# Oscillator scan: three stages' q in PSUM, one VectorE update for tanh and scan, ScalarE copies of q1 and q2

### Which function is being tuned?

```python
def _derivative(q, p, drive, coupling, bias):
    i_couple = jnp.tanh(q) @ coupling.T
    dq = q - q ** 3 / 3.0 - p + drive + i_couple + bias
    dp = EPSILON * (q + ALPHA - BETA * p)
    return (dq, dp)

def _rk4_step(q, p, drive, coupling, bias):
    dq1, dp1 = _derivative(q, p, drive, coupling, bias)
    dq2, dp2 = _derivative(q + 0.5 * DT * dq1, p + 0.5 * DT * dp1, drive, coupling, bias)
    dq3, dp3 = _derivative(q + 0.5 * DT * dq2, p + 0.5 * DT * dp2, drive, coupling, bias)
    dq4, dp4 = _derivative(q + DT * dq3, p + DT * dp3, drive, coupling, bias)
    q_next = q + DT / 6.0 * (dq1 + 2 * dq2 + 2 * dq3 + dq4)
    p_next = p + DT / 6.0 * (dp1 + 2 * dp2 + 2 * dp3 + dp4)
    q_next = jnp.clip(q_next, -CLAMP, CLAMP)
    p_next = jnp.clip(p_next, -CLAMP, CLAMP)
    return (q_next, p_next)
```

### What does the change do?

The places of stages 1 to 3 stand in two PSUM banks (stages 1 and 3 in one, 2 in the other), and so does the q of stage 3 that the next step's tanh reads (`opening_q`). `state` still writes them with one instruction; in stage 3 a second one writes `last_q` in SBUF. Tanh and the scan read PSUM. GpSimd and `third` need q1 and q2 in SBUF, so ScalarE copies them right behind the tanh, and the scans of stages 1 and 2 wait for the copy. The constants at the even places are set by six memsets of VectorE instead of two of GpSimd. The FFN's gate, up and down results move into the banks of the GRU's gates. The scan always stands behind tanh's rest on VectorE; before, it stood ahead of it in odd slots that had no other wide work. Its core:

```diff
-        FIELD_BANK, RZ_BANK, N_BANK, GATE_BANK, UP_BANK = 0, 2, 4, 6, 7
...
+        FIELD_BANK, RZ_BANK, N_BANK, Q_BANK = 0, 2, 4, 6
+        def gate_ps(tile):
+            return ps[:, RZ_BANK + tile % 2, 0:FC * N].rearrange("p (c n) -> p c n", c=FC)
...
+        def places(i):
+            return ps[:, Q_BANK + i % 2, i // 2 * W * STEPS:(i // 2 + 1) * W * STEPS].rearrange("p (w s) -> p w s", s=STEPS)
+        opening_q = ps[:, Q_BANK, 3 * W * STEPS:3 * W * STEPS + W]
...
@@ GpSimd, osc
-                    pool.wait_ge(state_ready, 4 * t + 1)
+                    pool.wait_ge(copied, 2 * t + 1)
                     TT(run[:], pair(t, 1), pair(t, 0), ALU.subtract).then_inc(run_ready, 1)
...
@@ ScalarE, osc
-                q = last_q[:] if i == 0 and t > 0 else q_record(t, i)[:, :, AT_H]
+                q = places(i)[:, :, AT_H] if i else opening_q if t > 0 else first[:, row(0), 1, :, AT_H]
                 nc.scalar.activation(th[:], q, ACT.Tanh).then_inc(tanh_ready, 1)
+                if i in (1, 2):
+                    if t > 0 and i == 1:
+                        act.wait_ge(third_ready, t)
+                    nc.scalar.activation(later[:, t % 2 * 3 + i - 1, 1, :, AT_H], q, ACT.Copy).then_inc(copied, 1)
...
@@ TensorE, gate_up and inputs
-                if tile > 0:
-                    pe.wait_ge(added_ready, tile)
+                if tile > 1:
+                    pe.wait_ge(h_ready, (tile - 1) * TILE)
...
-                if tile > 1:
-                    pe.wait_ge(h_ready, (tile - 1) * TILE)
+                pe.wait_ge(added_ready, tile + 1)
...
@@ VectorE
+            for i in range(1, 4):
+                nc.vector.memset(places(i)[:, :, 0:4:2], 0.0).then_inc(constants_ready, 1)
+                nc.vector.memset(places(i)[:, :, 4:8:2], 1.0).then_inc(constants_ready, 1)
...
             def polynomials(t, i):
+                if i in (1, 2):
+                    dve.wait_ge(copied, 2 * t + i)
...
                 nc.vector.tensor_tensor_scan(
-                    h_record(t, i + 1).rearrange("p w s -> p (w s)"), q_record(t, i).rearrange("p w s -> p (w s)"),
+                    h_record(t, i + 1).rearrange("p w s -> p (w s)"),
+                    (places(i) if i else first[:, row(t), 1]).rearrange("p w s -> p (w s)"),
                     terms_of(t, i).rearrange("p w s -> p (w s)"), 0.0, M, AD).then_inc(sum_ready, 1)
...
                 if i == 3:
-                    STT(out=last_q[:], in0=field(t, i), scalar=A[i], in1=total, op0=M, op1=AD).then_inc(state_ready, 1)
+                    STT(out=opening_q, in0=field(t, i), scalar=A[i], in1=total, op0=M, op1=AD).then_inc(state_ready, 1)
+                    STT(out=last_q[:], in0=field(t, i), scalar=A[i], in1=total, op0=M, op1=AD).then_inc(last_ready, 1)
                 else:
                     spread = [P, W, STEPS // 2]
-                    STT(out=q_record(t, i + 1)[:, :, 1:STEPS:2], in0=field(t, i).unsqueeze(2).broadcast_to(spread),
+                    STT(out=places(i + 1)[:, :, 1:STEPS:2], in0=field(t, i).unsqueeze(2).broadcast_to(spread),
                         scalar=A[i], in1=total.unsqueeze(2).broadcast_to(spread), op0=M, op1=AD).then_inc(state_ready, 1)
...
-                dve.wait_ge(state_ready, 4 * t + 2)
+                dve.wait_ge(copied, 2 * t + 2)
                 dve.wait_ge(run_third_ready, t + 1)
                 STT(out=third_pair[:], in0=pair(t, 2), scalar=2.0 / 3, in1=run_third[:], op0=M,
...
-                        if i % 2 and not wide:
-                            polynomials(now, i)
                         tanh_rest(now, i)
                     if t >= 0 and i == 2:
                         reset(t)
                     if now < S:
-                        if i % 2 == 0 or wide:
-                            polynomials(now, i)
+                        polynomials(now, i)
```

More of the change, by code:

```diff
@@ L1117, in issue @@
     def issue(slot):
-        found = ahead[0] <= slot
         while ahead[0] <= slot:
@@ L1121, in issue @@
             ahead[0] = next(instructions, math.inf)
-        return found
     return issue
@@ L1198, in scan_stage, with up_ps, down_ps @@
         ps = ctx.enter_context(nc.psum_tensor("s_ps", [P, 8, 512], F32))
-        FIELD_BANK, RZ_BANK, N_BANK, GATE_BANK, UP_BANK = 0, 2, 4, 6, 7
-        gate_ps, up_ps = (ps[:, b, 0:FC * N].rearrange("p (c n) -> p c n", c=FC) for b in (GATE_BANK, UP_BANK))
-        down_ps = ps[:, GATE_BANK, 0:2 * N].rearrange("p (c n) -> p c n", c=2)
+        FIELD_BANK, RZ_BANK, N_BANK, Q_BANK = 0, 2, 4, 6
+        def gate_ps(tile):
+            return ps[:, RZ_BANK + tile % 2, 0:FC * N].rearrange("p (c n) -> p c n", c=FC)
+        def up_ps(tile):
+            return ps[:, N_BANK + tile % 2, 0:FC * N].rearrange("p (c n) -> p c n", c=FC)
+        def down_ps(tile):
+            return ps[:, N_BANK + tile % 2, 0:2 * N].rearrange("p (c n) -> p c n", c=2)
+        def places(i):
+            return ps[:, Q_BANK + i % 2, i // 2 * W * STEPS:(i // 2 + 1) * W * STEPS].rearrange("p (w s) -> p w s", s=STEPS)
+        opening_q = ps[:, Q_BANK, 3 * W * STEPS:3 * W * STEPS + W]
         def pair(t, i):
@@ L1210, in h_record @@
             return first[:, row(t), 0] if i == 0 else fourth[:] if i == 4 else later[:, t % 2 * 3 + i - 1, 0]
-        def q_record(t, i):
-            return first[:, row(t), 1] if i == 0 else later[:, t % 2 * 3 + i - 1, 1]
         def terms_of(t, i):
@@ L1230, in scan_stage @@
         sum_ready, places_ready = sem("r_sum_ready"), sem("r_places_ready")
+        constants_ready, copied, last_ready = sem("r_constants_ready"), sem("r_copied"), sem("r_last_ready")
         run_ready, run_third_ready, third_ready = sem("r_run_ready"), sem("r_run_third_ready"), sem("r_third_ready")
@@ L1246, in scan_stage @@
         block = ctx.enter_context(nc.Block())
-        PREP, PLACES = 6, 5 + 2 * len(A)
+        PREP, PLACES = 6, 3 + 2 * len(A)
         w_f, magic = tiles["g_w_f"], magic_of(last)
@@ L1374, in _ @@
             pool.memset(first[:, :, 1, :, 4:8:2], 1.0).then_inc(places_ready, 1)
-            pool.memset(later[:, :, 1, :, 0:4:2], 0.0).then_inc(places_ready, 1)
-            pool.memset(later[:, :, 1, :, 4:8:2], 1.0).then_inc(places_ready, 1)
             for i, a in enumerate(A):
@@ L1487, in fill @@
                 if group > 0:
-                    pe.wait_ge(state_ready, 4 * FILL_STEPS * group)
+                    pe.wait_ge(last_ready, FILL_STEPS * group)
                 pe.wait_ge(drive_ready, 4 * (group * FILL_STEPS // DRIVE_STEPS) + 4)
@@ L1504, in osc @@
                 pe.wait_ge(tanh_ready, 4 * t + i + 1)
+                if i == 0 and t > 0:
+                    pe.wait_ge(last_ready, t)
                 for n in range(2):
@@ L1578, in gate_up @@
             def gate_up(tile):
-                if tile > 0:
-                    pe.wait_ge(added_ready, tile)
+                if tile > 1:
+                    pe.wait_ge(h_ready, (tile - 1) * TILE)
                 pe.wait_ge(a_ready, tile + 1)
-                for w, out, signal in ((gate_w, gate_ps, gate_done), (up_w, up_ps, up_done)):
+                for w, out, signal in ((gate_w, gate_ps(tile), gate_done), (up_w, up_ps(tile), up_done)):
                     if w is up_w:
@@ L1600, in down @@
                 pe.wait_ge(fuse_ready, tile + 1)
+                out = down_ps(tile)
                 for x in (f_hi, f_mid):
@@ L1605, in down @@
                         for c in range(FC):
-                            mm = nc.tensor.matmul(down_ps[:, n], down_w[:, c, n * P:(n + 1) * P], x[:, c, :],
+                            mm = nc.tensor.matmul(out[:, n], down_w[:, c, n * P:(n + 1) * P], x[:, c, :],
                                                   start=n == 0 and c == 0 and x is f_hi, stop=True,
@@ L1703, in polynomials @@
             def polynomials(t, i):
+                if i in (1, 2):
+                    dve.wait_ge(copied, 2 * t + i)
                 if i:
                     dve.wait_ge(state_ready, 4 * t + i)
+                    if t == 0:
+                        dve.wait_ge(constants_ready, 6)
                 elif t:
@@ L1721, in state @@
                 if i == 3:
-                    STT(out=last_q[:], in0=field(t, i), scalar=A[i], in1=total, op0=M, op1=AD).then_inc(state_ready, 1)
+                    STT(out=opening_q, in0=field(t, i), scalar=A[i], in1=total, op0=M, op1=AD).then_inc(state_ready, 1)
+                    STT(out=last_q[:], in0=field(t, i), scalar=A[i], in1=total, op0=M, op1=AD).then_inc(last_ready, 1)
                 else:
                     spread = [P, W, STEPS // 2]
-                    STT(out=q_record(t, i + 1)[:, :, 1:STEPS:2], in0=field(t, i).unsqueeze(2).broadcast_to(spread),
+                    STT(out=places(i + 1)[:, :, 1:STEPS:2], in0=field(t, i).unsqueeze(2).broadcast_to(spread),
                         scalar=A[i], in1=total.unsqueeze(2).broadcast_to(spread), op0=M, op1=AD).then_inc(state_ready, 1)
             def clipped_q(t):
```

(19 more changed lines are left out.)

### What did one profiled run look like?

The page is one execution under the profiler, slowest core; times in us unless marked ns, Lnnn a source line. Parts: engine busy times, 40 slices in busy tenths (PEclk is TensorE's granted clock), DMA queues, the critical chain, the costliest instruction groups (busy, mean ns, idle before and its releaser), DMA issues.

```text
span 697.2 us, 40786 instructions; the slowest of 8 cores (694.0 to 697.2 us)
## 1 busy us (share of the span) xinstructions
PE 599.6 (86%) x16006; PEld 521.3 (75%) x16006; DVE 515.9 (74%) x3352; ACT 232.6 (33%) x1122; POOL 347.8 (50%) x1372
## 2 busy tenths in 40 slices
PE   7899764688989889988888899999999988988773
PEld 3346543588888888888888889899999888888661
DVE  4564757878888877887777787777777899886745
ACT  2455242223535234423222334332233323332211
POOL 4579794544545444554444454445445455452310
PEclk9999855555555555555555555555555555555557
DMA  6940000000000000000000000000000000000000
GB/s 160 303 145 3 0 2 2 2 5 5 5 5 3 5 5 5 5 4 5 4 4 5 5 5 5 4 5 5 5 5 5 5 5 4 5 5 12 1 1 8
DMA packets 4724, 13.40 MB, mean 19 GB/s; under 512 B 946, under 2 KB 2290, under 8 KB 4404
## 3 DMA queue, kind: packets, MB, share of 16 engines
q1 hardware_dynamic: 4384, 10.60, 5.2%
q10 hardware_dynamic: 148, 0.20, 0.1%
HBM read 10.54 MB, written 0.26 MB: 15 GB/s over the span
## 4 chain that ended last, share of the span: by engine, by line
PE 60%; DVE 11%; ACT 7%; issue 5%; POOL 0%; DVEq 0%; POOLq 0%; ACTq 0%
PE s_ps L1501 28%; PE s_ps L1520 11%; ACT r_th L1399 6%; PE s_ps L1590 5%; PE s_ps L1629 4%; DVE r_later L1725 4%; PE s_ps L1606 2%; PE s_ps L2169 2%; DVE r_last_q L1722 2%; PE s_ps L1491 1%; PE s_ps L2122 1%; PE s_ps L2207 1%; ACT c_n L1464 1%; PE s_ps L1619 1%; PE s_ps L2148 1%
## 5 line engine op out<-in xcount | busy, mean ns | idle before, releaser
L1501 PE MATMUL s_ps<-r_th,w_c_mid 128*128 128x2 bf16 x2048 | 176.9, 170 | 45.5 <-ACT r_th L1399 45.0
L1501 PEld LDWEIGHTS s_ps<-r_th,w_c_mid 128*128 128x128 bf16 x2048 | 135.9, 104 | 72.5 <-ACT r_th L1399 65.7
L1501 PE MATMUL s_ps<-r_th,w_c_hi 128*128 128x2 bf16 x2048 | 166.7, 165 | 0.0
L1520 PE MATMUL s_ps<-hidden,w_hh_hi 128*128 128x2 bf16 x1536 | 145.5, 165 | 3.3 <-DVE hidden L1751 3.3
L1520 PE MATMUL s_ps<-hidden,w_hh_mid 128*128 128x2 bf16 x1536 | 145.3, 165 | 0.0
L1399 ACT ACTIVATE r_th<-r_later 128x4 f32<-128x4 f32 x384 | 79.9, 208 | 192.9 <-DVE r_later L1725 190.9
L1501 PEld LDWEIGHTS s_ps<-r_th,w_c_hi 128*128 128x128 bf16 x2048 | 141.4, 107 | 0.6
L1520 PE MATMUL s_ps<-c_h_mid,w_hh_hi 128*128 128x2 bf16 x1536 | 134.6, 165 | 0.0
L1342 POOL TENSOR_TENSOR r_scaled<-r_coef,r_later 128x8 f32<-128x8 f32 x384 | 78.7, 205 | 110.3 <-DVE r_later L1712 109.9
L1501 PE MATMUL s_ps<-r_th_mid,w_c_hi 128*128 128x2 bf16 x2048 | 126.5, 166 | 0.8 <-DVE r_th_mid L1700 0.3
L1520 PEld LDWEIGHTS s_ps<-hidden,w_hh_hi 128*128 128x128 bf16 x1536 | 122.0, 104 | 3.9 <-DVE hidden L1751 3.6
(11 more groups left out here) (355 smaller groups left out, 1661.2 us busy)
## 6 DMA issues: line engine op xcount, KB each, us to landing
l_w<-in_w_gate_up SPq DMA_DIRECT2D x1, 1408.0 KB, 19.0
g_w_f<-in_gate_w SPq DMA_DIRECT2D x1, 768.0 KB, 7.3
g_w_f<-in_up_w SPq DMA_DIRECT2D x1, 768.0 KB, 9.3
g_w_f<-in_down_w SPq DMA_DIRECT2D x1, 768.0 KB, 10.9
g_ih<-in_w_ih SPq DMA_DIRECT2D x1, 768.0 KB, 12.9
c_w<-in_w_hh SPq DMA_DIRECT2D x1, 768.0 KB, 14.3
l_qkv<-in_w_qkv SPq DMA_DIRECT2D x1, 768.0 KB, 21.2
l_w<-in_w_down SPq DMA_DIRECT2D x1, 704.0 KB, 20.4
```

The costliest lines, as they stand in the source:

```text
L1501: return nc.tensor.matmul(out[:, n * B:(n + 1) * B], w[:, m, n * P:(n + 1) * P], x[:, m], start=False, stop=True, skip_group_check=True)
L1520: mm = nc.tensor.matmul(out, w[:, k, c * P:(c + 1) * P], x, start=False, stop=True, skip_group_check=True)
```

### How fast was the old version?

| what | before |
|---|---|
| device time, median of 3 runs | 699.53 us (699.23 to 700.75) |
| the profiled execution | 699.27 us |
| its span, slowest core | 697.2 us (cores 694.0 to 697.2) |
| TensorE matmuls busy | 599.6 us, 86% |
| VectorE busy | 515.9 us, 74% |
| GpSimd busy | 347.8 us, 50% |
| ScalarE busy | 232.6 us, 33% |
| tanh of the oscillator, stages 1 to 3 | 384 calls, 208 ns each |
| update of q, stages 0 to 2 | 384 calls, 175 ns each |

### What did the forecast say?

The prediction took the oscillator scan's loop of VectorE, ScalarE and TensorE, about 0.98 us a stage, as the bound. 9 stages x 0.039 us gave 11 us over 32 tiles, less about 1, cut to 8.5: 691 us, range 682 to 701.

### Did it help?

Run time went up by 2.2%.

The changed kernel takes 714.64 us (median of 4 runs, 714.24 to 715.13), the kernel before 699.38 us on the same chip. The ratio is 1.0215, with a 95% interval of 1.0198 to 1.0233: 15.3 us slower, outside the range that was given.

A forecast was written before the change was run, and what follows sets the result against it.

The forecast's parts named there:

- The step that failed: Third stage of a step, whose scan waits for GpSimd's terms after q1 - q0, behind ScalarE's copy: nothing given.
- The tanh from PSUM: All four tanh calls of a step: 169 ns from PSUM against 208 from SBUF, so each ends 39 ns sooner.
- VectorE's write to PSUM: Update of q: taken as equal to SBUF; 60 ns longer would give about 709 us; chance of slower overall 0.20.
- The stages full of matmuls: 6 of a tile's 16 stages, where TensorE runs from coupling to coupling without a gap in 0.99 us: no gain.
- The remaining gain: 9 stages x 0.039 us a tile, 11 us over 32 tiles, less about 1, then 8.5 after other waits.
- The rival of a cost on VectorE and in the PSUM banks: Experiments' theory for the scan: slower PSUM writes, one more update and scans waiting for copies cost the time; no chance given.

### Why was the prediction wrong?

The main cause of the 15.3 us is GpSimd's wait for ScalarE's copy of q1, the q that stage 0 hands to stage 1. With q1 in PSUM, GpSimd's q1 - q0 takes it from a copy that ScalarE makes behind its tanh; the median start of q1 - q0 (steps 8 to 125 of the traces) moved from 0.36 to 0.60 us after the start of q1's update. In the order of GpSimd's program q1 - q0 and its third stand in front of the terms of stage 2, which don't need them (the stages of a step are 0 to 3). Those terms came 0.22 us later (1.45 instead of 1.23 us after q1's update), the scan of stage 2 waited for them (between 100 and 600 us of the span, VectorE's waits for terms of GpSimd ahead of the scans of stages 0 to 2 rose from 1.1 to 19.3 us), and the stretch from that stage's tanh to the next grew from 1.044 to 1.203 us: 20.4 us over 128 steps. With that one wait taken away, by forming the difference from the q1 of the step before, the changed kernel took 695.2 us; with a copy of q1 and that one wait added to the kernel before, it took 721.0 instead of 699.5. With q1 written to SBUF by a second update of VectorE in place of the copy, the changed kernel took 698.5.

- **The step that failed.** The prediction saw that the third stage of a step waits for terms that GpSimd forms after q1 - q0, now behind the copy, and gave "nothing" for it: no gain of 0.039 us, and no loss. The stretch became 0.159 us longer, four times that gain, and in each of the 128 steps. The trace of the kernel before had the slack: in the median stage 2's terms ended 0.19 us ahead of its scan's start, and the shortest such distance, in stage 3, is 0.10. So some 0.09 us stood against the 0.22 by which the terms then moved, and by this estimate the scan had to come 0.13 us later. Measured from q1's update it came 0.14 later, at 1.79 instead of 1.65 us. The gain of 0.024 us of stage 1 only lengthens that wait, which makes it 0.16, beside the 0.159 measured.
- **The tanh from PSUM** was forecast to end 39 ns sooner; it takes 174 instead of 208 ns, 34 less. This step held, nearly to its size.
- **VectorE's write to PSUM** was taken as equal to one to SBUF, and 60 ns more was named as the strongest way to a slower kernel, with about 709 us (699.5 and 21 ns in each of 512 stages make 710). It costs 8 to 9 ns: 183 instead of 175 for the update that writes q four times, 170 instead of 161 for that of the last stage. The kernel did become slower, but not in that way. The Trainium skill ("Perfetto Trace Analysis", "Optimizing Scalar/DVE Operations") gives an access overhead of about 93 ns for ScalarE on SBUF and 51 on PSUM, for VectorE 60 and 125; it calls these engine-busy times and puts a profiled latency at about twice as much, so profiled durations are set beside them only roughly. For ScalarE the trace agrees in direction and rough size: 34 ns, beside 42 as an estimate from these figures. For VectorE 8 to 9 ns were measured, beside 65 as an estimate from them, and the measurement decides, at least for a write of an operation that reads PSUM anyway.
- **The stages full of matmuls**, 6 of 16, were to gain nothing, because TensorE ran through 36 matmuls in 0.99 us without a gap. That held only in part. In the one of the six that is a stage 1 of the oscillator, the median from tanh to tanh in the first half of the scan fell from 0.991 to 0.960 us: TensorE had happened to finish just as the tanh came, and could pass its 36 matmuls faster. In the one that is a stage 0 it fell by 0.01, and in the one that is a stage 3 TensorE kept its 0.98 us from the first coupling matmul to the next stage's. The other three are each a stage 2, which lost by GpSimd's wait.
- **The remaining gain** was put at 8.5 us, with 0.039 us in each of 9 stages of 16. Without GpSimd's wait it is 4.3 us (695.2 against 699.5). On average stages 1 and 3 gain 0.022 and 0.014 us, while stage 0, which has the second update in front of it, gains nothing: there tanh's rest, the part beyond bfloat16 that VectorE forms, starts 0.227 us after the tanh, in the other stages 0.207. That is 0.02 us of the lost gain; where the rest of it went was not settled. With a second update of VectorE added for q1, the stage behind it grew by 0.027 us, but there a GpSimd instruction that had just begun also made the tanh's rest longer.

The rival of a cost on VectorE and in the PSUM banks is excluded as the main cause: the changed kernel with all of these costs, and without GpSimd's wait, is 0.6% faster than the one before.

### What carries over to other kernels?

Moving a value to a place from which one of its readers doesn't take it means a copy, and the copy's price is not its own 0.17 us on an engine with room (ScalarE, 32% busy) but the delay of that reader and of all that stands behind it in its queue. Before saying "off the critical path", take the two numbers from the trace: how far ahead of its consumer the late result now ends, less the shortest distance that the trace shows (here 0.19 less 0.10 us), and by how much it will move (here 0.22); if the second is larger, the difference is paid in every round. An engine that was in 0% of the critical chain and 50% busy came to hold 10% of it, with 2% more busy time (347.8 to 354.6 us).

### What did the runs show of the hardware?

A tanh of 128x4 values by ScalarE is 34 ns shorter when it reads PSUM than when it reads SBUF (174 and 208), while VectorE's update hardly minds where it writes (8 to 9 ns more in PSUM), and its prefix scan over 32 places takes 224 ns from either. A second VectorE instruction of the same inputs starts 0.07 us behind the first (358.42 and 358.49 in the changed kernel) though each takes 0.15 to 0.17. A small VectorE instruction can be longer beside GpSimd: in the kernel with a second update for q1, VectorE's tanh rest of stage 1 took 0.198 instead of 0.164 us in 61 of 118 steps, in 60 of them with GpSimd's q1 - q0 begun some 0.03 us ahead of it.
